# Three layer norms moved into the attention tiles, and three feed-forward stages rearranged

### Which function is being tuned?

```python
def _layernorm(x, axis=-1, eps=1e-05):
    m = jnp.mean(x, axis=axis, keepdims=True)
    v = jnp.var(x, axis=axis, keepdims=True)
    return (x - m) / jnp.sqrt(v + eps)
...
x = x + attention(layernorm(x), context)        # first attention (l0x)
h = layernorm(x)                                # eight-bit layer (l0f)
scale = max(max(abs(h)) / 127, 1e-5)            # one number for all tokens
x = x + clip(round(h / scale), -128, 127) @ weight_int8.T * scale * weight_scale + bias
...
x = x + attention(layernorm(x), context)        # fourth attention (l3x)
h = layernorm(x)                                # input of the last layer (l3a, l3e)
```

### What does the change do?

The first and the fourth attention get an argument `after`: in the steps that follow the end of a tile they also take statistics, moments and reciprocal deviation of its new value, and normalize it; the first one also takes its largest magnitude. The eight-bit stage loses its first pass, and its loop is rewritten: ScalarE rounds, TensorE transposes float32, ScalarE takes the rounding constant away as it keeps the result, VectorE scales and adds, GpSimd adds the bias. The separate copy and normalize stage goes. In the ternary stage the last relu on VectorE comes behind the squares of the first three tiles. In the expert stage the second product has its operands swapped, so that its result needs no transposes, and three row buffers stand in place of four.

```diff
+                    context=None, key_mask=None, score_mask=None, ln_scale=None, ln_shift=None, dense=0, clears=(), zeros=None, after=None):
...
+    kept, normed_after, top_after = after if after is not None else (g.x, None, None)
...
+    after_parts = ATTENTION_PARTS + (-4, -5)
...
-            def step(far, ahead, a, b, e, c, d):
+            def after_rstd_of(tile):
+                s = tile.of(2)
+                wait_tile(pool, after_eps_ready, tile)
+                wait_tile(pool, after_normed, tile, 2)
+                nc.gpsimd.tensor_tensor(after_rstd[:, s:s + 1], after_eps[:, s:s + 1], g.minus_half[:, 0:1], ALU.pow).then_inc(after_rstd_ready, 1)
+            def step(far, ahead, a, b, e, c, d, f, h):
                 if b and masked:
                     shift(b)
                 if far:
                     rstd_of(far)
                 if a:
                     block_keys(a)
-
-            run_steps(pool, tiles, ATTENTION_PARTS, step)
+                if f and after is not None:
+                    after_rstd_of(f)
+            run_steps(pool, tiles, after_parts, step)
 
...
             def add_output(tile):
                 wait_tile(dve, output_ready, tile)
-                row = tile_of(g, tile.t)
-                nc.vector.tensor_tensor(row, row, out_bank, ALU.add).then_inc(tile_done, 1)
-
-            def step(far, ahead, a, b, e, c, d):
+                nc.vector.tensor_tensor(tile_in(kept, tile.t), tile_of(g, tile.t), out_bank, ALU.add).then_inc(tile_done, 1)
...
+            def statistics_after(tile):
+                wait_tile(dve, tile_done, tile)
+                nc.vector.bn_stats(after_stats[:, tile.of(2), :], tile_in(kept, tile.t)).then_inc(after_stats_ready, 1)
+            def moments_after(tile):
+                wait_tile(dve, after_stats_ready, tile)
+                nc.vector.bn_aggr(after_mean_var[:, tile.of(2), :], after_stats[:, tile.of(2), :]).then_inc(after_mean_ready, 1)
+            def add_eps_after(tile):
+                s = tile.of(2)
+                wait_tile(dve, after_mean_ready, tile)
+                wait_tile(dve, after_rstd_ready, tile, 2)
+                nc.vector.tensor_scalar(after_eps[:, s:s + 1], after_mean_var[:, s, 1:2], LN_EPS, None, ALU.add).then_inc(after_eps_ready, 1)
+            def normalize_after(tile):
+                s = tile.of(2)
+                wait_tile(dve, after_rstd_ready, tile)
+                nc.vector.scalar_tensor_tensor(tile_in(normed_after, tile.t), tile_in(kept, tile.t), after_mean_var[:, s, 0:1],
+                                               bcast(after_rstd[:, s:s + 1], [(0, P)]), ALU.subtract, ALU.mult).then_inc(after_normed, 1)
+            def top_of(tile):
+                wait_tile(dve, after_normed, tile)
+                nc.vector.tensor_reduce(top_after[:, tile.t:tile.t + 1], tile_in(normed_after, tile.t), X, ALU.max, apply_absolute_value=True)
+            def step(far, ahead, a, b, e, c, d, f, h):
+                if after is None:
+                    f, h = None, None
                 if b:
                     take_scores(b)
                 if ahead:
                     normalize(ahead)
+                if h:
+                    normalize_after(h)
                 if far:
                     statistics(far)
+                if f:
+                    statistics_after(f)
                 if b:
                     maxima(b)
                 if far:
                     moments(far)
+                if f:
+                    moments_after(f)
+                if far:
                     add_eps(far)
+                if f:
+                    add_eps_after(f)
+                if h and top_after is not None:
+                    top_of(h)
                 if c:
...
@@ -692,7 +747,7 @@
                 if c:
                     divide(c)
 
-            run_steps(dve, tiles, ATTENTION_PARTS, step)
+            run_steps(dve, tiles, after_parts, step)
 
...
-def int8_ffn_phase(nc, g, weight_int8, weight_scale, bias):
+def int8_ffn_phase(nc, g, normed_all, token_max, weight_int8, weight_scale, bias):
...
+    def rows_of(kept, n):
+        return kept[:, n * STREAMS:(n + 1) * STREAMS, :].rearrange("p t d -> p (t d)")
...
+        @block.sync
+        def _(sp):
+            sp.dma_start(raw_int[:, :], weight_int8).then_inc(weights_loaded, 16)
+            sp.dma_start(bias_rows[:, :], row_on_all(bias, P)).then_inc(rows_loaded, 16)
+            sp.dma_start(scale_rows[:, :], row_on_all(weight_scale, P)).then_inc(rows_loaded, 16)
+            sp.wait_ge(weights_loaded, 16)
+            sp.wait_ge(rows_loaded, 32)
+        @block.gpsimd
+        def _(pool):
+            pool.wait_ge(rows_loaded, 32)
+            for n in range(groups):
+                rows = g.x[:, n * STREAMS:(n + 1) * STREAMS, :]
+                nc.gpsimd.tensor_tensor(rows, rows, bcast(bias_rows[:, :], [(0, STREAMS), (1, P)]), ALU.add).then_inc(biased, 1)
         @block.vector
         def _(dve):
-            nc.vector.tensor_copy(raw[:, :], raw_int[:, :]).then_inc(weight_float, 1)
-            dve.wait_ge(weight_turned, 1)
-            nc.vector.tensor_copy(weight_T[:, :], psum[:, 0, 0:P])
-            def norm(i, n):
-                dve.wait_ge(lns[n].rstd_ready, i + 1)
-                t0 = (i * 2 + n) * STREAMS
-                for s in range(STREAMS):
-                    nc.vector.tensor_scalar(normed_all[:, bass.ds(t0 + s, 1), :].rearrange("p a d -> p (a d)"), tile_of(g, t0 + s),
-                                            lns[n].mean_var[:, s, 0:1], lns[n].rstd[:, s:s + 1], ALU.subtract,
-                                            ALU.mult).then_inc(normed_ready, 1)
-                dve.wait_ge(normed_ready, t0 + STREAMS)
-                nc.vector.tensor_reduce(token_max[:, bass.ds(t0, STREAMS)], normed_all[:, bass.ds(t0, STREAMS), :], X, ALU.max,
-                                        apply_absolute_value=True).then_inc(max_ready, 1)
-
-            norm_groups(nc, dve, g, lns, norm)
-            dve.wait_ge(max_ready, groups)
             nc.vector.tensor_reduce(lane_max[:, :], token_max[:, :], X, ALU.max).then_inc(lane_max_ready, 1)
+            for m in range(2):
+                nc.vector.memset(round_cols[:, m:m + 1], -ROUND if m else ROUND)
...
             nc.vector.tensor_reduce(all_max[0:1, :], psum[0:1, 1, 0:P], X, ALU.max).then_inc(scale_step, 1)
...
-            nc.vector.reciprocal(x_scale_inv[:, :], x_scale[:, :])
-
-        @block.gpsimd
-        def _(pool):
-            with pool.Fori(0, groups // 2) as i:
-                for n in range(2):
-                    group_rstd(nc, pool, g, i, lns[n])
+            nc.vector.reciprocal(x_scale_inv[:, :], x_scale[:, :]).then_inc(scale_ready, 1)
+            dve.wait_ge(weights_loaded, 16)
+            nc.vector.tensor_copy(raw[:, :], raw_int[:, :]).then_inc(weight_float, 1)
+            dve.wait_ge(weight_turned, 1)
+            nc.vector.tensor_copy(weight_T[:, :], psum[:, 0, 0:P]).then_inc(weight_ready, 1)
+            dve.wait_ge(rows_loaded, 32)
+            for n in range(groups):
+                dve.wait_ge(dot_ready, n + 1)
+                if n >= 2:
+                    dve.wait_ge(group_done, n - 1)
+                nc.vector.scalar_tensor_tensor(product[:, n % 2, :].rearrange("p (t d) -> p t d", d=P),
+                                               dot_banks[n % 2].rearrange("p (t d) -> p t d", d=P), x_scale[:, 0:1],
+                                               bcast(scale_rows[:, :], [(0, STREAMS), (1, P)]), ALU.mult, ALU.mult).then_inc(product_ready, 1)
+                dve.wait_ge(product_ready, n + 1)
+                dve.wait_ge(biased, n + 1)
+                nc.vector.tensor_tensor(rows_of(g.x, n), rows_of(g.x, n), product[:, n % 2, :], ALU.add).then_inc(group_done, 1)
...
+            def turn(n):
+                pe.wait_ge(rounded_ready, n + 1)
+                if n >= 2:
+                    pe.wait_ge(ints_kept, n - 1)
+                for s in range(STREAMS):
+                    last = nc.tensor.transpose(turn_banks[n % 2][:, P * s:P * s + P], rounded[:, n % 2, P * s:P * s + P], g.ident[:, :])
+                last.then_inc(turned, 1)
+            def dot(n):
+                pe.wait_ge(ints_kept, n + 1)
+                if n >= 2:
+                    pe.wait_ge(product_ready, n - 1)
+                for s in range(STREAMS):
+                    last = nc.tensor.matmul(dot_banks[n % 2][:, P * s:P * s + P], ints_T[:, n % 2, P * s:P * s + P], weight_T[:, :],
+                                            start=True, stop=True)
+                last.then_inc(dot_ready, 1)
...
-        def _(dve):
-            with dve.Fori(0, groups // 2) as i:
-                n0 = dve.snap(i * 2)
-                for b in range(2):
-                    t0 = (n0 + b) * STREAMS
-                    source = normed_all[:, bass.ds(t0, STREAMS), :].rearrange("p t d -> p (t d)")
```

(170 more changed lines are left out.)

50 lines of the change are left out of this document (3 added, 47 removed).

### What does the profiler show before the change?

One profiled execution on the slowest core, in us unless ns is written; L12 is line 12 of the kernel. 1 busy time (PEld: TensorE's weight loads), 2 busy tenths in 40 slices (PEclk: granted clock), 3 DMA queues, 4 the chain that ended last, 5 costly groups with the idle time before them and its releaser, 6 DMA issues. The chain is left out here.

```text
span 4137.4 us, 85617 instructions
## 1 busy us (share of the span) xinstructions
PE 3081.1 (74%) x30388; PEld 2355.5 (57%) x30388; DVE 2662.2 (64%) x7428; ACT 2093.8 (51%) x4467; POOL 1921.0 (46%) x1821
## 2 busy tenths in 40 slices
PE   4999159999944469999995019949993899733994
PEld 3877036666623358888884004527783677632553
DVE  4777766666568768888885102237777677565655
ACT  3776025555558748888882004417662566411331
POOL 3665111111123347777761564426663566376442
PEclk9999569999956579999996559969996899755997
DMA  3000023333281033333321112240000993011225
GB/s 76 13 14 6 2 75 129 127 131 131 115 138 35 1 96 103 102 96 104 100 78 44 40 53 67 67 111 14 13 12 1 148 156 37 34 47 47 66 66 157
DMA packets 277102, 295.21 MB, mean 71 GB/s; under 512 B 41942, under 2 KB 228186, under 8 KB 276186
## 3 DMA queue, kind: packets, MB, share of 16 engines
q1 hardware_dynamic: 251738, 251.29, 24.9%
q0 software_dynamic: 16640, 34.37, 2.4%
q10 hardware_dynamic: 8320, 4.19, 0.3%
HBM read 132.62 MB, written 157.16 MB: 70 GB/s over the span
## 5 line engine op out<-in xcount | busy, mean ns | idle before, releaser
L1325 POOL TENSOR_TENSOR l1x_rstd<-l1x_var_eps,minus_half 128x1 f32<-128x1 f32 x64 | 37.0, 578 | 505.6 <-DVE l1x_var_eps L1525 505.6
L2969 POOL DMA_INDIRECT regions_out<-l3e_answers,l3e_answer_row x136 | 135.3, 995 | 156.3 <-DVE l3e_answers L3101 153.0
L2553 POOL DMA_INDIRECT rows_out<-l2f_answers,l2f_answer_row x128 | 122.5, 957 | 140.8 <-DVE l2f_answers L2654 111.0
L405 POOL TENSOR_TENSOR l3a_probs<-l3a_probs,l3a_negmax 128x1024 f32<-128x1024 f32 x64 | 121.6, 1900 | 137.7 <-DVE l3a_negmax L623 137.7
L405 POOL TENSOR_TENSOR l3x_probs<-l3x_probs,l3x_negmax 128x1024 f32<-128x1024 f32 x64 | 121.6, 1900 | 135.1 <-DVE l3x_negmax L623 135.1
L405 POOL TENSOR_TENSOR l0x_probs<-l0x_probs,l0x_negmax 128x1024 f32<-128x1024 f32 x64 | 121.6, 1900 | 135.0 <-DVE l0x_negmax L623 135.0
L1140 PE MATMUL l1f_psum<-ident,l1f_hidden_rounded 128*128 128x128 f32 x256 | 65.4, 425 | 140.9 <-ACT l1f_hidden_rounded L1201 127.9
L3014 PE MATMUL l3e_psum<-l3e_w_in,l3e_rows_T 128*128 x272 | 155.1, 653 | 19.3 <-issue 15.3
L3053 ACT ACTIVATE l3e_rows_T<-l3e_psum,l3e_ln_shift,l3e_ln_scale 128x128 f32<-128x128 f32 x136 | 62.2, 457 | 205.5 <-PE l3e_psum L3007 205.5
L2635 ACT ACTIVATE l2f_hidden_buf<-l2f_psum,l2f_fc_bias 128x512 f32<-128x512 f32 x128 | 87.9, 687 | 144.3 <-PE l2f_psum L2593 144.3
L1488 ACT COPY l1x_next_values<-l1x_psum 128x512 f32<-128x512 f32 x128 | 74.9, 585 | 166.0 <-PE l1x_psum L1399 166.0
(11 more groups left out here) (509 smaller groups left out, 11012.9 us busy)
## 6 DMA issues: line engine op xcount, KB each, us to landing
regions_in<-zeros SPq DMA_DIRECT2D x1, 33800.0 KB, 236.9
next_keys<-l1x_next_keys SPq DMA_DIRECT2D x64, 512.0 KB, 2.6
next_values<-l1x_next_values SPq DMA_DIRECT2D x64, 512.0 KB, 2.8
l2x_keys_T<-next_keys SPq DMA_DIRECT2D x64, 512.0 KB, 4.1
l2x_values<-next_values SPq DMA_DIRECT2D x64, 512.0 KB, 3.6
l3e_rows<-regions_in SPq DMA_DIRECT2D x136, 65.0 KB
rows_in<-zeros SPq DMA_DIRECT2D x1, 8320.0 KB, 60.7
l2f_rows<-rows_in SPq DMA_DIRECT2D x32, 260.0 KB, 2.7
```

Of the source, the lines that this page charges most:

```text
L405: nc.gpsimd.tensor_tensor(probs[:, s, :].rearrange("p (h k) -> p h k", k=SEQ), probs[:, s, :].rearrange("p (h k) -> p h k", k=SEQ), bcast( ...
L2553: pool.indirect_dma_start(rows_out[:, :], bass.IndirectOffsetOnAxis(answer_row[:, n % BUFS, s:s + 1], 0), answers[:, n % BUFS, s, :], None ...
L2969: pool.indirect_dma_start(rows_out[:, :], bass.IndirectOffsetOnAxis(answer_row[:, b, :], 0), answers[:, b, :], None).then_inc(answers_sent ...
```

### How long did it take before?

| | before |
|---|---|
| time, median of 3 runs (4137.7 to 4142.2) | 4141.8 us |
| the profiled execution: time, span | 4139.2 us, 4137.4 us |
| TensorE busy, VectorE busy, ScalarE busy, GpSimd busy | 74%, 64%, 51%, 46% |
| first attention (l0x), last write of the activations | 423.6 us |
| eight-bit stage (l0f), from then to the first statistics of the next stage | 423.6 to 575.7 us |
| fourth attention (l3x), last write of the activations | 3149.9 us |
| copy and normalize stage, from then to the first statistics of the last attention (l3a) | 3149.9 to 3217.0 us |
| one tile of l3x in its steady stretch | 5.50 us |
| TensorE busy and its granted clock, 2780 to 3140 us (l3x) | 353.6 of 360 us, 0.98 |
| one group of the expert stage (2567.82 to 2575.57 us) | 7.75 us |
| in it, transposes of the answers (L2608, four) | 0.60 us |
| one group of the ternary stage, ScalarE and VectorE busy, 1169 to 1410 us | 189 and 194 of 241 us |
| VectorE waits of l3x in each tile, ahead of L657 | 1.03 us |
| one normalization of a tile (L649), one statistics of a tile (L633) | 0.34 us, 0.29 us |

### Faster or slower?

The edit saved 3.3% of the run time.

The kernel after the change takes 4001.4 us (median of 4 runs, 3997.1 to 4005.9) and the kernel before, beside it, 4140.3 us; the ratio is 0.9665, with a 95% interval of 0.9648 to 0.9682. The change makes it faster by 139 us. It moves two layer norms into the attentions, the one of the eight-bit layer and the one behind the fourth attention; the title's three is a miscount.

The account below looks back on a forecast made before the run. Three stages lose work that nothing else covers, mostly VectorE's, while a ring through VectorE and GpSimd sets the attentions' tile: 4142 - 105 - 56 + 56 - 11 - 4 = 4022 us, between 3985 and 4055.

Parts of the forecast that it names:

- Eight-bit stage: Stage after the first attention: from 152 us to 47 us with a new loop paced by two VectorE operations, saving 105 us.
- those 11 us: Eight-bit stage: 8 us of loads and scale chain plus 3 us to fill the loop.
- the 11 us to the next stage: Eight-bit stage: the way from its loop to the next stage, counted in its 47 us.
- Copy and normalize stage: Stage after the fourth attention: of 66 us some 10 stay as drain and next-stage loads, saving 56 us.
- Attentions: First and fourth attention: the norms make a tile 0.44 us longer, 64 tiles 28 us, both attentions 56 us.
- the ring: Both attentions: chain through VectorE and GpSimd closing within one tile, 5.94 us where a tile took 5.50 us.
- Ternary stage: Ternary stage: the new order gives ScalarE its first square earlier, saving perhaps 4 us.
- Expert stage: Expert stage: 0.43 us of transposes dropped in a TensorE-bound group; 0.35 us times 32 groups saves 11 us.
- its start at 4142: Whole kernel: the time before the change, 4142 us, from which the forecast subtracted its savings.
- the 0.35 of the forecast: Expert stage: 0.35 us saved in each of 32 groups.
- The slower side: Whole kernel: the change makes it slower, chance 0.04.

### Why was the prediction right, and where a term was off?

What was predicted: 4022 us, from 105 us saved in the eight-bit stage, 56 in the copy and normalize stage, 56 lost in the two attentions, 11 saved in the expert stage and 4 in the ternary stage. What came: 4001.4 us.

- **The main cause of the outcome** is that two passes over all tiles, in which hardly more than VectorE worked, became part of attentions whose VectorE has waits. With the norms taken out of both attentions again and all else left as changed, the kernel took 4068.2 us against 4001.4: 67 us of the 139. The two stretches behind the attentions grew by 64 and 57 us there, and the attentions shrank by 27 and 28. The rest, by the traces, is the new eight-bit loop and its start (41 us: 110.9 us with the pass in place, against 152.1 before), the ternary order (17 us, shown by a run with the old order alone), the expert stage (9 us), and some 5 us that were not followed. The new loop and the expert stage were not put back alone.
- **Eight-bit stage, predicted -105 us, measured -105.2, in part by luck.** The step was that VectorE's two operations set the pace of the new loop, and they do. But the forecast gave 16 groups 25 us, where its own 0.75 and 0.69 us add up to 23, and the loop took 27.0: the addition took 0.98 us beside GpSimd's additions of the bias (the first of them 1.62) and 0.69 alone. Loads, scale chain and the filling of the loop took 9.1 us where 11 were allowed, and this cancelled it. No row stood behind those 11 us, nor behind the 11 us to the next stage, which took 10.8.
- **Copy and normalize stage, predicted -56, measured -56.8.** Drain and loads stayed, 10.3 us.
- **Attentions, predicted 0.44 us more a tile and +28 us each, measured 0.45 us and +26.5 and +27.6 us.** The step was a ring, a chain of instructions that has to close once in every tile: VectorE's largest scores, then on GpSimd the shift of the scores, the power that gives the old norm's deviation, the block of keys and the same power for the new norm, then on VectorE the new normalization and the statistics ahead of the next largest scores. The trace after shows each link, and the 0.44 us that the new normalization waits for the new power. With that normalization taken one step later, which opens the ring with the same work, the kernel took 3965.4 us, 36 less, and a tile 5.66 us. The attentions lost 54 us by the change and are 34 shorter with the ring open. What holds the remaining 20 (5.66 us a tile against 5.50) was not followed link by link; in that kernel VectorE still waits for TensorE in each tile (0.65 us on average in the fourth attention, from 2700 to 3000 us), so VectorE is not full.
- **What the ring picture missed** is a link that no semaphore makes. With GpSimd's new power taken ahead of the old power and the keys, the ring by semaphores was open, and the tile still took 5.93 us; with the new normalization one step later as well it stayed at 5.93 us and the kernel at 3994.1. VectorE's old normalization had come to lie beside GpSimd's block of keys and ended only behind it (0.90 us in place of 0.34). In the changed kernel the same happens, for 0.05 us a tile, and does not count, since the new normalization waits for the new power, which comes behind the keys in any case. So it did not touch the forecast; it spoiled that of the run with the power early, which was expected at 3974 us and took 3993.9.
- **Ternary stage, predicted -4 us, measured -19.3: the term that was mis-sized.** The mechanism was named, that ScalarE gets its first square earlier; 4 us is 0.25 us for each of 16 groups, and no row was given for it. From ScalarE's first relu of a group to its first activation it took 2.69 us before and 1.50 after, 1.19 us less, because the first square had stood behind VectorE's relu of the fourth product and that relu's wait. ScalarE had waited 1.13 us in the group for that square, and this wait went. With the old order put back alone the stage took 16.9 us more, and the kernel 4016.7 us. This term is 15 of the 21 us by which the forecast was high; 2 more are its start at 4142 where the kernel before took 4140.3 beside the changed one, and the rest are moves of 2 us or less in other stretches, which were not followed.
- **Expert stage, predicted -11, measured -9.3.** The transposes of the answers went, 0.44 us of each group by start distances (0.60 us is their duration, which overlaps the next product). The swapped product took 3.74 us in place of 3.60, so a group went from 7.74 to 7.45 us in the median, 0.30 us less and not the 0.35 of the forecast.
- **The slower side, given a chance of 0.04, did not come.** A tile of the attentions grew by 0.45 us and no more, and TensorE was granted 0.99 of its full clock in the fourth attention, busy 330 of 360 us where it had been busy 354 and granted 0.98.

### What carries over to other kernels?

A pass that one engine does alone is worth its whole length; inside a pipeline the same work costs what it adds to the tightest ring (here 121 us of passes went, for 54 us in the attentions). So write the ring down link by link from one tile's timeline before putting the work in. Place a new consumer two steps behind its producer when the producer is the last thing that another engine does in its step: here that was worth 36 us for one changed number. Then look at what VectorE does beside GpSimd in the new order: with GpSimd's power early, the same change of one number gained nothing (3994.1 us against 3993.9), as VectorE's old normalization had come to lie beside GpSimd's keys. In an engine's program order, an instruction that waits for the last of several inputs belongs behind those whose inputs come first.

### What did the runs show of the hardware?

VectorE's normalization reads two operands from SBUF (the activations and the broadcast deviation). In every trace, wherever it started inside GpSimd's block of keys and over 0.2 us before the end of that block, it ended 0.14 to 0.16 us behind that end, however early it had started: 0.25 us before it in the changed kernel (0.39 us long), 0.75 us before it in the two kernels that had the power early (0.90 us long), and 0.98 us before it in one tile of the first attention of the kernel before (1.12 us long). Alone it took 0.34 us. So in these traces it was held until GpSimd's instruction had ended, and not slowed in proportion. The masked copy of the scores, which reads PSUM and one operand from SBUF, took 1.22 or 1.23 us beside the same keys and also 1.23 us in the drain of the first attention, where no keys are made.

In the eight-bit loop an addition with two SBUF operands took 0.98 us beside GpSimd's additions (the first of them 1.62 us) and 0.69 once GpSimd had ended. Of GpSimd's own additions the first three took 1.28 us, the third while VectorE's addition of 1.62 us ran, and the others 1.71 to 1.74 us. The product with one operand in PSUM took 0.74 us there, and 0.75 in the kernel before, where GpSimd did not work beside it.

Of these operations the ones held up are those with both inputs in SBUF (0.34 to 0.90 us, 0.69 to 0.98 us); those with an input in PSUM kept their time (1.23 us, 0.74 us). Two inputs in SBUF are not enough for it, though: in the ternary stage of the changed kernel a product of VectorE that reads two operands from SBUF (L1070, at 1207.79 us) kept its 0.69 us beside one of GpSimd's that started with it, and there GpSimd's took 1.51 us in place of 1.27.
